# Two transformer layers on one core: a compact triangular inverse, column groups, a new order of the main stage, and norms and expert choice moved inside the first stage

## The chip, the cores and the metric

The kernel runs on one core of a Trainium2 chip. The time is the device time of one execution in microseconds (us). The engines are TensorE (PE), VectorE (DVE), ScalarE (ACT), GpSimd (POOL) and SyncE (SP), which issues the transfers. Each engine runs its own list of instructions in order; semaphores tie them together.

## What is computed

Everything is float32. `x` has 4 batches of 1024 tokens of width 128. Cut to what matters:

```python
xn = layernorm(x)
x = x + attn0(xn) + expert0(xn)      # 16 heads of 8, causal; per batch ONE of 8 experts, by mean(xn) @ Wr
xn = layernorm(x)
x = x + delta(xn) + moe(xn)          # 16 heads of 64; 16 experts of 176, 4 per token, and a shared one
# delta, per head and chunk of 64 tokens, with the state S (64x64) carried from chunk to chunk:
#   q, k, v from short convolutions + silu + projections; q, k of unit length; alpha, beta, gate by sigmoids
#   o = q S + (q k^T with decays, masked) v;  o = rmsnorm(o) * gate;  out = o @ Wo
#   for each token: S = S * a;  S = S + (b k)(v - k^T S)        -> a triangular solve per chunk
```

## The kernel before

`norm` (line 861) normalizes a batch on DVE, PE turns it (`norm_turn`, 426) and ACT copies it into `xnT`. In the first stage all four batches are normalized and turned, then all keys are made (`p_k`, 440), and then the attention runs over the batches: `project` (values, queries; 451, 455), `scores` (467), block maxima on DVE (`block_max`, 923), `maxima` (485), `scores_t` (498 to 504) with the exponentials on ACT (1490), `values` (519) with `read_out` (938) and `combine` on DVE. `choose` (DVE, with L534 on PE) finds the expert of each batch before the first read-out; POOL then fetches the expert's weights. The expert product follows (`hidden` 554, `back` 564), and while it runs each batch's second norm and `logits` (572). `gate(z)` (DVE, lines 1022 to 1088) chooses the experts per token for two batches at a time, `prepare` and `output_bias` add biases and scale `w_o`; `spread_weights` (606) transposes the routing weights, which go to DRAM (`cw_park`) and come back spread over partitions. `phase_end` closes the stage.

The main stage has 64 units: `place(u)` makes of a unit one tile of 128 tokens (two chunks of 64) and 8 of the 16 heads. Each engine's order is written out in a list (`PE_SLOT`, `DVE_SLOT`, `ACT_SLOT`, `POOL_SLOT`, from line 126): an entry is a step's name and a lag, and `walk` issues in slot s each step for unit s - lag. A segment `mix` is one of the 200 steps of the expert mixture (three in each slot, a fourth in every eighth): on PE two products of 512 columns (835, 838) and a down product (825) of the mixture step before; sigmoid on ACT (1452 to 1456), products on DVE (1409, 1413) and POOL (1847, times the routing weight).

A unit's steps, with the engine that does them: projections `q`, `k` (655), `au` (668), `v` (674) on PE; `ss` (681) sums the squares of q and k over each head: 8 products of a 128x128 weight by 2 columns; `cum` (688), its exponentials on ACT; `gx`, `qp`, `kp`, `km` on DVE (1172 to 1179); `la` (700) makes the products of a chunk, `mk` masks them; POOL scales (`lc`, 1808) and cuts two levels (`cm`, 1816, 1817). The inverse of the triangular 64x64 matrix of each head and chunk goes: `dc`, `dcp`, `tr` bring the 16x16 diagonal blocks together, `el` on POOL solves them (15 times L1832 and L1834), `ytc` (DVE, 1283 to 1289) spreads them and transposes, `um0` (ACT, 1654, 1656) makes the block diagonal matrices `Tm` and `Um`, and five calls of `each` on PE (626; 16 products of 64x64 by 64 columns each: p32, p32t, p32u, p64, p64u) join blocks of 16 to 32 and 32 to 64, with `pm1`, `pm2` on ACT (1668, 1674) and `tsub`, `usub`, `usub2` on DVE (1296, 1302, 1308) between them. The state: `ws` (751), `r` (DVE, 1323), `tw` (760), `y` (ACT, 1681), `su` (770), `sadd` (DVE, 1349), first for one chunk (0), then the other (1). The output: `oa` (779), `ob` (792), `oc`, `osq`, `orr`, `onn`, `on`, `ot` (800), `op` (808), `opa`.

PSUM banks 2 to 4 are taken in turn (`bank_turns`), banks 0 and 1 belong to `la`, `ws`, `oa`, banks 5 to 7 to the mixture.

Of the kernel before, what the change touches and what calls it, by code (L numbers as in the profile page):

```python
# [35 lines left out]
def constants():  # L36
# [11 lines left out]
    parts["two"] = (c[:, None] == np.arange(2)[None, :])  # L48
# [131 lines left out]
READ_OUT = {"lo": "loi", "bg": "bgx", "q": "qe", "k": "kt", "au": "lge", "v": "vb", "ss": "nx", "cum": "en", "la": "mk", "p32": "pm1", "p32t": "tsub",  # L180
# [23 lines left out]
class Memory:  # L204
# [18 lines left out]
def memory(nc, ctx, ins, out):  # L223
# [16 lines left out]
    m.wt = sb("wt", [P, 3, 3 * P])  # L240
# [66 lines left out]
    m.b2r = take(B, D)  # L307
# [26 lines left out]
    m.sq = take(R_SQ, 2, KH)  # L334
    m.lg = take(R_LG, KH)
# [12 lines left out]
    m.Cm = take(R_CM, 2, HH, BLK)  # L348
# [16 lines left out]
    m.nw = take(2, 2, HH)  # L365
# [44 lines left out]
def tensor_program(pe, m):  # L410
# [20 lines left out]
    for b in range(B):  # L431
        norm_turn(0, b)
# [394 lines left out]
    def mix(i):  # L827
# [11 lines left out]
        if i >= 1:  # L839
            down(i - 1)  # L840
# [1160 lines left out]
```

## Time and profile before

| | |
|---|---|
| median of 3 runs | 2439.73 us (2427.88 to 2441.15) |
| the profiled execution | 2440.41 us, span 2438.6 us |
| PE busy | 2186.7 us (90%) |
| DVE busy | 2006.5 us (82%) |
| POOL busy | 1418.4 us (58%) |
| ACT busy | 1300.0 us (53%) |
| mean granted TensorE clock | 0.960 of full speed |
| transfers | 102 MB, 42 GB/s on the mean |

A line of the profile names a line of the kernel, an engine, an operation, its output and input, the shape and a count. "Idle before" is how long the engine had nothing to do ahead of it, with what ended that. PE records overlap each other, since matmuls are pipelined: their durations add up to more than the time that they take, and the time between the starts of two groups is the better measure. A float32 product shows as two instructions.

### The profile page before, as it was taken

How to read it: one execution, taken by the hardware profiler on the slowest of the kernel's cores; microseconds unless marked ns; L12 is line 12 of the kernel's file. 1: busy time of each engine (PE TensorE's matmuls, PEld its weight loads, DVE VectorE, ACT ScalarE, POOL GpSimd, SP SyncE). 2: the span in 40 equal slices, each digit the busy share in tenths (PEclk: the TensorE clock that was granted, in tenths of full speed). 3: DMA queues.
4: the chain of work that ended last, by engine and by line, in shares of the span. 5: the costliest groups of instructions: out<-in, count | busy, mean ns of one | idle time of the engine just before them, and what ended most of it. 6: DMA issues, size and time to landing. Idle time of an engine off the chain costs nothing. (4 is left out here: it accounts for less than half of the span.)

```text
span 2438.6 us, 75722 instructions
## 1 busy us (share of the span) xinstructions
PE 2186.7 (90%) x29796; PEld 1574.8 (65%) x29796; DVE 2006.5 (82%) x4069; ACT 1300.0 (53%) x2578; POOL 1418.4 (58%) x2577
## 2 busy tenths in 40 slices
PE   5889558999999999999999999899999999999987
PEld 3666425666666666666666666676666666667766
DVE  5663667889898889889998989888988898898885
ACT  2223146565656565655565565556565656565542
POOL 0100017765766677756765777667665776567772
PEclk9889779999999999999999999999999999999998
DMA  3100021111111111111111111111111110111100
GB/s 114 23 2 18 0 65 61 41 41 47 47 47 38 48 40 47 35 51 47 48 38 47 48 43 44 39 47 47 47 38 47 47 46 29 51 48 47 36 13 6
DMA packets 61359, 102.00 MB, mean 42 GB/s; under 512 B 8958, under 2 KB 35518, under 8 KB 60863
## 3 DMA queue, kind: packets, MB, share of 16 engines
q1 hardware_dynamic: 60302, 94.79, 12.8%
q8 instruction: 239, 3.92, 0.7%
q0 software_dynamic: 704, 2.37, 0.4%
q14 instruction: 114, 0.93, 0.1%
HBM read 94.77 MB, written 2.36 MB: 40 GB/s over the span
## 5 line engine op out<-in xcount | busy, mean ns | idle before, releaser
L626 PEld LDWEIGHTS ps<-work 64*64 64x64 f32 x10240 | 347.2, 135 | 130.8 <-DVE work L1315 89.5
L626 PE MATMUL ps<-work 64*64 64x64 f32 x10240 | 382.6, 222 | 49.1 <-DVE work L1315 48.6
L1834 POOL TENSOR_TENSOR work<-work 128x120 f32<-128x120 f32 (+14 forms) x960 | 374.7, 390 | 75.2
L1832 POOL TENSOR_TENSOR work<-work 128x120 f32<-128x120 f32 (+14 forms) x960 | 334.1, 348 | 75.3
L1452 ACT ACTIVATE work<-ps 128x512 f32<-128x512 f32 x200 | 119.3, 597 | 391.7 <-PE ps L835 391.7
L1847 POOL TENSOR_TENSOR work<-work 128x512 f32<-128x512 f32 x176 | 236.2, 1342 | 129.2 <-DVE work L1413 129.2
L1793 POOL TENSOR_TENSOR work<-work 128x512 f32<-128x512 f32 x64 | 67.1, 1048 | 372.8 <-PE ps L751 372.8
L835 PE MATMUL ps<-xnT,wt 128*128 128x512 f32 x400 | 220.9, 635 | 11.4 <-DVE work L1409 11.4
L825 PE MATMUL ps<-work,wt 128*128 128x512 f32 x400 | 209.5, 606 | 6.7 <-POOL work L1847 6.5
L838 PE MATMUL ps<-xnT,wt 128*128 128x512 f32 x400 | 206.2, 597 | 0.0
L1454 ACT ACTIVATE work<-work,cst 128x512 f32<-128x512 f32 (+3 forms) x248 | 176.5, 712 | 8.0
L1409 DVE TENSOR_TENSOR work<-ps,work 128x512 f32<-128x512 f32 x200 | 136.8, 684 | 42.6 <-ACT work L1456 41.2
L1574 ACT ACTIVATE work<-ps,b_qk 128x256 f32<-128x256 f32 x256 | 107.0, 469 | 110.2 <-PE ps L655 110.1
L760 PE MATMUL ps<-work 64*64 64x64 f32 x2048 | 145.5, 222 | 19.8 <-DVE work L1323 15.2
L1456 ACT ACTIVATE work<-work 128x512 f32<-128x512 f32 (+3 forms) x248 | 153.8, 620 | 7.9
L760 PEld LDWEIGHTS ps<-work 64*64 64x64 f32 x2048 | 132.1, 138 | 31.6 <-issue 16.1
L825 PEld LDWEIGHTS ps<-work,wt 128*128 128x128 f32 x400 | 73.5, 191 | 112.4 <-issue 78.3
L1179 DVE TENSOR_TENSOR work<-work 128x512 f32<-128x512 f32 x192 | 143.8, 752 | 0.1
L1140 DVE SCALAR_TENSOR_TENSOR work<-xnT,small,work 128x256 f32<-128x256 f32 x144 | 139.6, 969 | 5.1
L681 PEld LDWEIGHTS ps<-cst,work 128*128 128x128 f32 x1024 | 124.2, 192 | 29.5 <-issue 29.1
L838 PEld LDWEIGHTS ps<-xnT,wt 128*128 128x128 f32 x400 | 77.7, 194 | 100.3 <-issue 88.3
L1413 DVE TENSOR_TENSOR work<-ps,work 128x512 f32<-128x512 f32 x176 | 121.8, 692 | 18.7 <-DVE work L1409 0.5
(243 smaller groups left out, 5079.1 us busy)
## 6 DMA issues: line engine op xcount, KB each, us to landing
wt<-in_w_mix SPq DMA_DIRECT2D x200, 192.0 KB, 2.4
work<-cw_park SPq DMA_DIRECT2D x64, 256.0 KB, 3.3
work<-cw_park SPq DMA_DIRECT2D x32, 224.0 KB, 3.2
work<-cw_park SPq DMA_DIRECT2D x32, 192.0 KB, 3.0
work<-cw_park SPq DMA_DIRECT2D x32, 160.0 KB, 2.8
work<-cw_park SPq DMA_DIRECT2D x32, 128.0 KB, 3.0
work<-cw_park SPq DMA_DIRECT2D x32, 96.0 KB, 2.8
xres<-in_x SPq DMA_DIRECT2D x4, 512.0 KB, 7.4
```

The lines of the kernel that those rows point to most:

```text
L626: ins = pe.matmul(out[q, h * 64:(h + 1) * 64], lhs[q, h, :], rhs[q, h, :], start=True, stop=True)
L760: ins = pe.matmul(out[q, h * 64:(h + 1) * 64], m.Um[q, u % R_UM, h, :], h8(m.V[:, u % R_V, :])[q, h, :], start=True, stop=True)
L825: pe.matmul(bank(7), m.wt[:, i % 3, 2 * P:3 * P], m.acts[:, i % 2, :], start=(it == 0), stop=(it == IT - 1)).then_inc(s["p_d"], 1)
L835: pe.matmul(bank(5), m.wt[:, i % 3, 0:P], xT(m, b, at, 512), start=True, stop=True).then_inc(s["p_g"], 1)
L838: pe.matmul(bank(6), m.wt[:, i % 3, P:2 * P], xT(m, b, at, 512), start=True, stop=True).then_inc(s["p_u"], 1)
L1140: ins = dve.scalar_tensor_tensor(z, m.xnT[:, b, at + k:at + k + GT], m.convw[:, c, k:k + 1], a, ALU.mult, ALU.add)
L1179: return dve.tensor_tensor(dst, src[:, :, t * P:(t + 1) * P], e, ALU.mult)
L1454: own.inc(act.activation(dst, dst, ACT.Ln, bias=one[0:dst.shape[0], :]))
L1456: act.activation(dst, dst, ACT.Exp, scale=-1.0).then_inc(s[signal], 1)
L1832: own.inc(pool.tensor_tensor(prod[:, :, 0:k, :], bc(Lsub[:, :, j + 1:16, j], 3, 4), bc(X16[:, :, j, :], 2, k), ALU.mult))
L1834: ins = pool.tensor_tensor(X16[:, :, j + 1:16, :], X16[:, :, j + 1:16, :], prod[:, :, 0:k, :], ALU.subtract)
L1847: pool.tensor_tensor(m.acts[:, i % 2, :], m.s_g[:, i % 2, :], m.cwB[:, i % 3, :], ALU.mult).then_inc(s["act"], 1)
```

## The change

First stage: x of batch 0 is loaded first. Only batches 0 and 1 are normalized ahead of the attention, with their keys; batches 2 and 3 are normalized, turned and given their keys inside the attention of batches 0 and 1. `choose` goes to batch 2. The bias additions and the scaling of `w_o` go from DVE to POOL. `gate` handles one batch at a time (four calls).

Main stage: the inverse is kept compact (`Tc`, `Uc`: 32 columns per head instead of 64 with zeros). `each` moves 32 columns; p32t, p64 and p64u use 32x32 blocks; p64 reads the masked matrix itself, so `cm` makes one level. `um0` falls; `tcm` (ACT) does the masks of `ytc`, `uct` (DVE) its second transposition, `uex` (ACT) spreads `Uc` to 64 columns for `tw`, `usub2` goes to ACT. `tw` writes the heads in turn to the two column halves, and `y` swaps them back. `ss` becomes 4 products of a 128x32 weight by 256 columns, in four column groups, followed by a copy (`ssc`, ACT) and two transposes (`sst`). `gx` goes to POOL, `nn` and `onn` have fewer operations, `el` is cut in three segments (4, 5 and 6 of its 15 steps). The down product runs two mixture steps behind, with 4 weight buffers; the group's end (`m_out`, `y_add`) is one step later. The orders of all four engines are new.

```diff
-    parts["two"] = (c[:, None] == np.arange(2)[None, :])
+    parts["two"] = (c[:, None] == np.arange(32)[None, :])
...
 PE_SLOT = (
...
+    ("oa", 6), ("p64", 5), ("su1", 6), ("lo", -1), ("bg", -2), ("ob", 6), ("ketr", 4), ("p32u", 5), ("mix", -5), ("ws0", 5), ("q", 1), ("p64u", 5),
+    ("v", 4), ("la", 3), ("mix", 0), ("tw0", 5), ("cum", 2), ("au", 1), ("ss", 2), ("mix", 0), ("su0", 5), ("sst", 2), ("k", 0), ("mix8", 7),
+    ("op", 8), ("ws1", 5), ("p32", 4), ("ot", 7), ("tw1", 5), ("p32t", 4),
 )
...
 POOL_SLOT = (
-    ("cm", 1), ("lc", 0), ("mix", -2), ("kex", 0), ("k0", 0), ("mix8", -2), ("mix", -1), ("el", 0), ("mix", -4), ("v2", 1),
+    ("ela", 2), ("mix8", 5), ("elb", 2), ("mix", 0), ("elc", 2), ("cm", 2), ("mix", -3), ("gx", 0), ("k0", 1), ("lc", 1), ("v2", 2), ("mix", -8),
+    ("kex", 0),
 )
...
+    pe.wait_ge(s["ld_c"], 16)
+    norm_turn(0, 0)
+    pe.wait_ge(s["ld_s"], 7 * 16)
+    keys(0)
     project(0)
+    norm_turn(0, 1)
+    keys(1)
...
         for hp in range(HP):
             values(b, hp)
+            if b + 2 < B and hp == 0:
+                norm_turn(0, b + 2)
+            if b + 2 < B and hp == 2:
+                keys(b + 2)
...
-                ins = pe.matmul(out[q, h * 64:(h + 1) * 64], lhs[q, h, :], rhs[q, h, :], start=True, stop=True)
+                ins = pe.matmul(out[q, h * 32:(h + 1) * 32], lhs[q, h, :], rhs[q, h, :], start=True, stop=True)
...
-            for hp in range(HPH):
-                ins = pe.matmul(out[:, 8 * a + 2 * hp:8 * a + 2 * hp + 2], m.sq[:, u % R_SQ, a, hp * P:(hp + 1) * P], C("two"), start=True, stop=True)
+            for y in range(2):
+                k = 32 * (2 * a + y)
+                ins = pe.matmul(out[k:k + 32, 0:2 * P], C("two"), m.sq[:, u % R_SQ, a, 2 * y * P:(2 * y + 2) * P], start=True, stop=True)
...
-        each(out, m.Um[:, u % R_UM], m.Pm).then_inc(s["p_2"], 1)
+        pe.wait_ge(s["uc"], u + 1)
+        for h in range(HH):
+            for lo_ in low_rows:
+                ins = pe.matmul(out[lo_, h * 32:(h + 1) * 32], m.Uc[lo_, u % R_UC, h, :], m.Pm[lo_, h, 0:32], start=True, stop=True)
+        ins.then_inc(s["p_2"], 1)
...
-        each(out, m.Cm[:, u % R_CM, 1], m.Tm[:, u % R_TM]).then_inc(s["p_4"], 1)
+        for h in range(HH):
+            for lo_, hi_ in zip(low_rows, high_rows):
+                ins = pe.matmul(out[hi_, h * 32:(h + 1) * 32], m.Lc[lo_, u % R_LC, h, 32:64], m.Tc[lo_, u % R_TC, h, :], start=True, stop=True)
+        ins.then_inc(s["p_4"], 1)
...
-            ins = pe.matmul(out[q, h * 64:(h + 1) * 64], m.Um[q, u % R_UM, h, :], h8(m.V[:, u % R_V, :])[q, h, :], start=True, stop=True)
+            to = each_chunk[(c + h) % 2]
+            ins = pe.matmul(out[to, h * 64:(h + 1) * 64], m.Um[q, u % R_UM, h, :], h8(m.V[:, u % R_V, :])[q, h, :], start=True, stop=True)
...
-        if i >= 1:
-            down(i - 1)
...
+        if i >= 2 and not (it == 2 and g > 0):
+            down(i - 2)
...
         norm(1, b)
-        if b == B - 2:
-            prepare()
-            gate(0)
-    gate(1)
-    output_bias(B - 1)
+        if b >= 1:
+            gate(b - 1)
+    gate(B - 1)
...
+    def uex(u):
+        act.wait_ge(s["usub"], u + 1)
...
+            act.activation(m.Um[:, u % R_UM, :, 32 * z:32 * z + 32], m.Uc[:, u % R_UC], ACT.Copy, scale=C("half_of")[:, z:z + 1]).then_inc(s["uex"], 1)
```

## Rows read from the trace of the kernel before

**Rows 1.** The page: the span, and each engine's busy time, share and instructions.

```profile
span 2438.6 us, 75722 instructions
...
PE 2186.7 (90%) x29796; PEld 1574.8 (65%) x29796; DVE 2006.5 (82%) x4069; ACT 1300.0 (53%) x2578; POOL 1418.4 (58%) x2577
```

**Rows 2.** Busy us of PE, PEld, DVE, ACT, POOL by stretch; granted clock; DMA.

```profile
500.00:2300.00 1800.00, 1693.08 (x23812) 1210.46 (x23810) 1585.82 (x3081) 1064.21 (x2139) 1221.14 (x2225) 0.99 0.15 45
1296.00:1329.00 33.00, 28.99 (x398) 19.99 (x398) 26.15 (x52) 15.19 (x30) 18.41 (x37) 0.92 0.17 51
```

**Rows 3.** PE in order of time, two slots: start us, us, line, operation, count, idle before.

```profile
1324.10 2.08 PE L674 MATMUL ps<-w_v,work 128*128 128x512 f32 x2 [2.61 <-DVE work L1349]
...
1332.40 1.14 PE L760 MATMUL ps<-work 64*64 64x64 f32 x16
1333.47 1.16 PE L688 MATMUL ps<-cst,work 128*128 128x128 f32 x8
...
1339.79 0.68 PE L770 MATMUL ps<-work 64*64 64x64 f32 x16
1340.40 1.13 PE L668 MATMUL ps<-w_au,work 65*128 65x512 f32 x2
...
1348.85 1.84 PE L681 MATMUL ps<-cst,work 128*128 128x2 f32 x16
1350.56 0.63 PE L800 MATMUL ps<-cst,work 128*128 128x128 f32 x4
...
1357.51 1.15 PE L626 MATMUL ps<-work 64*64 64x64 f32 x32
1358.59 1.12 PE L674 MATMUL ps<-w_v,work 128*128 128x512 f32 x2
```

**Rows 4.** PE in order of time, first layer and start of the main stage.

```profile
14.06 1.94 PE L426 MATMUL ps<-cst,work 128*128 128x128 f32 x8 [14.06 <-DVE work L888]
...
48.77 1.14 PE L467 MATMUL ps<-work 32*128 32x512 f32 x8 [0.95 <-DVE work L915]
...
96.93 2.05 PE L519 MATMUL ps<-work 128*64 128x18 f32 x64
...
104.26 0.64 PE L485 MATMUL ps<-cst,work 128*32 128x128 f32 x16 [2.14 <-DVE work L932]
...
297.93 1.97 PE L426 MATMUL ps<-cst,work 128*128 128x128 f32 x8 [24.05 <-DVE work L888]
...
320.98 3.58 PE L606 MATMUL ps<-cst,work 128*16 128x128 f32 x16 [16.01 <-DVE work L1088]
330.23 1.94 PE L635 MATMUL ps<-xnT,small 128*64 128x256 f32 x4 [5.67 <-POOL work L1775]
```

**Rows 5.** DVE's lines, 500 to 2300 us: count, busy us, mean ns, idle before.

```profile
L1286 DVE TENSOR_SCALAR work<-work,cst 128x128 f32<-128x128 f32 x112 | 98.8, 922 | 2.0
...
L1174 DVE TENSOR_TENSOR work<-work 128x8 f32<-128x8 f32 x56 | 59.8, 1067 | 1.9
...
L1349 DVE TENSOR_TENSOR work<-work,ps 128x256 f32<-128x256 f32 x106 | 44.1, 416 | 27.7 <-PE ps L770 27.7
...
L1308 DVE TENSOR_TENSOR work<-work,ps 128x512 f32<-128x512 f32 x56 | 36.3, 649 | 0.0
L1172 DVE COPY work<-work 128x8 f32<-128x8 f32 x55 | 35.4, 643 | 0.0
...
L1232 DVE TENSOR_TENSOR work<-work 128x8 f32<-128x8 f32 x56 | 20.5, 365 | 0.0
```

**Rows 6.** The same view for POOL (two lines) and ACT (one).

```profile
L1817 POOL TENSOR_TENSOR work<-work,cst 128x512 f32<-128x512 f32 x56 | 71.8, 1282 | 0.0
...
L1834 POOL TENSOR_TENSOR work<-work 128x96 f32<-128x96 f32 x56 | 39.1, 698 | 4.4
...
L1644 ACT COPY work<-work 128x256 f32<-128x256 f32 x56 | 22.1, 395 | 13.5 <-POOL work L1808 13.5
```

**Rows 7.** DVE in order of time, the first normalization.

```profile
7.83 1.64 DVE L868 BATCH_NORM_STATS2 small<-xres 128x6 f32<-128x128 f32 x8 [6.15 <-DMA xres<-in_x]
```

More of the change, by code:

```diff
@@ L126 @@
 PE_SLOT = (
-    ("k", 2), ("su0", 6), ("au", 2), ("ws1", 6), ("p32u", 5), ("mix8", 2), ("lo", 0), ("p32t", 5), ("op", 9), ("bg", -1), ("mix", 0), ("ss", 3),
-    ("ot", 8), ("oa", 6), ("tw1", 6), ("ob", 6), ("p64", 5), ("la", 3), ("su1", 6), ("q", 1), ("p64u", 5), ("v", 4), ("ws0", 5), ("mix", 2),
-    ("ketr", 4), ("tw0", 5), ("cum", 2), ("mix", 1), ("p32", 4),
[3 rows of a table added]
 )
 DVE_SLOT = (
[3 rows of a table removed]
+    ("tsub", 6), ("kp", 4), ("sg1", 7), ("km", 4), ("sadd1", 7), ("clip", 3), ("dcp", 5), ("tr", 5), ("bgx", -1), ("usub", 6), ("kec", 5), ("qp", 4),
+    ("r0", 6), ("cvm", -2), ("mix", 1), ("cv", -2), ("vb", 5), ("onn", 8), ("mix", 2), ("on", 8), ("sg0", 6), ("nn", 4), ("mk", 4), ("mix8", 8),
+    ("sadd0", 6), ("ytc", 5), ("nx", 3), ("vn", 5), ("uct", 5), ("r1", 6), ("opa", 9), ("orr", 7), ("mix", -5),
 )
 ACT_SLOT = (
-    ("oc", 10), ("pm2", 9), ("csA", 2), ("osq", 10), ("qe", 5), ("mix", 6), ("um0", 8), ("dc", 7), ("bgs", 3), ("y0", 9), ("mix", 5), ("ep", 6),
-    ("em", 6), ("pm1", 8), ("ke_", 5), ("lge", 5), ("sq", 6), ("loA", 3), ("onl", 10), ("mix8", 5), ("mix", 3), ("lgl", 5), ("ote", 11), ("y1", 9),
-    ("nl", 6),
+    ("y0", 2), ("osq", 3), ("ep", -1), ("lge", -2), ("em", -1), ("ssc", -1), ("mix", -9), ("lgl", -2), ("mix8", 4), ("tcm", 1), ("ke_", -3),
+    ("pm1", 1), ("y1", 2), ("ote", 4), ("pm2", 1), ("onl", 3), ("dc", 0), ("csA", -6), ("loA", -5), ("oc", 2), ("mix", -3), ("uex", 1), ("bgs", -6),
+    ("nl", -1), ("qe", -3), ("usub2", 1), ("sq", -2), ("mix", -4),
 )
 POOL_SLOT = (
-    ("cm", 1), ("lc", 0), ("mix", -2), ("kex", 0), ("k0", 0), ("mix8", -2), ("mix", -1), ("el", 0), ("mix", -4), ("v2", 1),
+    ("ela", 2), ("mix8", 5), ("elb", 2), ("mix", 0), ("elc", 2), ("cm", 2), ("mix", -3), ("gx", 0), ("k0", 1), ("lc", 1), ("v2", 2), ("mix", -8),
+    ("kex", 0),
 )
@@ L176, in routed @@
     return i // IT * ROUTED + min(i % IT + 1, ROUTED)
-READ_OUT = {"lo": "loi", "bg": "bgx", "q": "qe", "k": "kt", "au": "lge", "v": "vb", "ss": "nx", "cum": "en", "la": "mk", "p32": "pm1", "p32t": "tsub",
+READ_OUT = {"lo": "loi", "bg": "bgx", "q": "qe", "k": "kt", "au": "lge", "v": "vb", "ss": "ssc", "sst": "nx", "cum": "en", "la": "mk", "p32": "pm1", "p32t": "tsub",
             "p32u": "usub", "p64": "pm2", "p64u": "us2", "ketr": "kec", "ws0": "r0", "ws1": "r1", "tw0": "y0", "tw1": "y1", "su0": "st0", "su1": "st1",
@@ L334, in memory @@
     m.sq = take(R_SQ, 2, KH)
+    m.ssT = take(256)
     m.lg = take(R_LG, KH)
@@ L728, in p64u @@
         pe.wait_ge(s["usub"], u + 1)
-        each(out, m.Pm, m.Um[:, u % R_UM]).then_inc(s["p_5"], 1)
+        for h in range(HH):
+            for lo_, hi_ in zip(low_rows, high_rows):
+                ins = pe.matmul(out[lo_, h * 32:(h + 1) * 32], m.P2[hi_, h, :], m.Uc[hi_, u % R_UC, h, :], start=True, stop=True)
+        ins.then_inc(s["p_5"], 1)
     def ketr(u):
@@ L991, in vector_program @@
     spread(1)
-    choose()
     for b in range(B):
-        xs = m.xres[:, b * TT:(b + 1) * TT, :]
-        own.inc(dve.tensor_tensor(xs, xs, bc(m.pbb, 1, TT), ALU.add))
+        if b + 2 < B:
+            own.wait()
+            norm(0, b + 2)
+        if b == 2:
+            choose()
         for hp in range(HP):
@@ L1061, in gate @@
         own.wait()
-        for n in range(n0, n0 + NT // 2):
+        for n in range(n0, n0 + TT):
             own.inc(dve.max(m.top8[:, n, :], m.ra[:, n, :]))
@@ L1680, in y @@
             act.wait_ge(s[f"p_su{c}"], u)
-        act.copy(m.Y[q], bank(m.bank[f"tw{c}", u])[q]).then_inc(s[f"y{c}"], 1)
+        for z in range(2):
+            ins = act.copy(h8(m.Y)[q, z::2, :], h8(bank(m.bank[f"tw{c}", u]))[slice(64 * ((c + z) % 2), 64 * ((c + z) % 2) + 64), z::2, :])
+            if z == 0:
+                own.inc(ins)
+            else:
+                ins.then_inc(s[f"y{c}"], 1)
     def oc(u):
@@ L1766, in pool_program @@
                 pool.wait_ge(s[f"ld_w{a}"], 16)
+    pool.wait_ge(s["v_bd"], 4 * B)
+    for b in range(B):
+        xs = m.xres[:, b * TT:(b + 1) * TT, :]
+        own.inc(pool.tensor_tensor(m.b2r[:, b, :], m.b2r[:, b, :], m.pbb, ALU.add))
+        own.wait()
+        pool.tensor_tensor(xs, xs, bc(m.b2r[:, b, :], 1, TT), ALU.add).then_inc(s["x2"], 1)
     for b in range(2, B):
```

421 lines of the change are left out of this document (228 added, 193 removed), and 7 rows, old and new, of tables (DVE_SLOT, SEMAPHORES).

## The prediction

> **What bounds the kernel now.** I read the page's engine totals first: TensorE (PE) is busy 90% of the span and VectorE (DVE) 82% [rows 1]. The busy time by stage then tells where. The first 330 us are the first layer and the routing; the first matmul of the main stage starts at 330.23 [rows 4]. From there to the end of the span at 2438.6 us [rows 1] are 2108 us, and they hold 64 units of work in one pipeline. In the steady stretch 500 to 2300 us 56 units pass (each line that runs once per unit has x56 [rows 5]), so a unit, which I call a slot, takes 1800 / 56 = 32.14 us. Of it PE is busy 1693.08 / 56 = 30.23 us, DVE 28.32, ACT 19.0, POOL 21.8 [rows 2]. PE sits idle 32.14 - 30.23 = 1.91 us per slot. DVE's many short instructions leave gaps between them that are not counted as busy (a chain of waits on its own results), about 1 us per slot, so DVE has hardly 3 us to spare either: two engines near their limit that wait for each other in order. PE sets the slot; the first thing to ask of each edit is what it takes off PE in the steady slot, the second whether the other three queues can follow the faster PE.
>
> **How PE's price is read.** Matmul records overlap, so I take the time from one group's start to the next one's start where both stand [rows 3]. A call of `each` (16 products of 64x64 weights by 64 columns, 32 instructions) takes 1358.59 - 1357.51 = 1.08 us alone, and 1.0 with a neighbour of its kind; I use 1.04. Five such calls make the solve (p32, p32t, p32u, p64, p64u). `tw0` takes 1333.47 - 1332.40 = 1.07, `su0` 1340.40 - 1339.79 = 0.61, `ss` 1350.56 - 1348.85 = 1.71, and the four 128x128 transposes behind it (`ot`) 0.63 with their tail.
>
> **The main stage, part by part, per slot.**
>
> Compact inverse, p32 and p32u: the columns go from 64 to 32, the weights stay 64x64. What sets a short product's time is seen in the first layer: L519 has 128x64 weights and 18 or fewer columns, and 64 of its instructions take 2.05 us [rows 4], 1.0 per 32 without the tail, two column halves in turn. That is what 64 columns cost here too, so the weight load of 64 columns already sets the pace (31 ns per instruction with two tiles in turn, 62 ns within a tile). Halving the moved columns therefore gains nothing: 0. Bounds: nothing gained, or half of 1.04 each if streaming set it after all (-1.04 for both).
>
> p32t, p64, p64u: 32x32 weights, 32 columns, two tiles. `ss` shows a 128-wide load at 1.71 / 16 = 107 ns per instruction, L519 a 64-wide one at 62 ns. On that line 32 wide is about 40 ns, and 16 instructions per tile take 0.64 us. Bounds: 0.5 (half of 1.0) and 1.04 (no gain). Gain 3 x (1.04 - 0.64) = 1.20.
>
> `tw`: the same 16 products, but the output alternates between two column halves. That is just the pattern of `su` (one row half, columns in turn), 0.61 against 1.07. Gain 2 x 0.46 = 0.92. Bounds 0.8 to 1.0.
>
> Column groups in `ss`: eight loads of 128x128 weights that move 2 columns become four products of 256 columns with 128x32 weights, in four column groups. L485 is the same shape (128x32 weights, column groups of 32, twice the products at half the columns) and takes 0.64 us [rows 4]; gain 1.71 - 0.64 = 1.07. Added: two transposes `sst`, 0.28. Net 0.79. Bounds: 1.0 gained, or 0.8 lost if the four groups ran one after another at 0.56 us each (half of the 1.12 that the 512 columns of L674 take [rows 3]). The ScalarE copy `ssc` that `sst` waits for lies under a whole mixture place and `su0` (over 3 us of PE work), so I cost it at nothing; were it bare it would be about 0.9 us.
>
> Sum on PE: 1.20 + 0.92 + 0.79 = 2.91, so 30.23 - 2.91 = 27.3 us of work per slot.
>
> Down product two steps behind: its matmul is the same; it removes PE's wait for POOL's product at the mixture's end, which is mostly covered in the steady slot already. With it the group's end (`m_out`, `y_add`) moves one mixture step later. That matters: once in eight slots PE waits 2.61 us for DVE's state addition and then runs at a granted clock of 0.92 over the 33 us around it, against 0.99 on the whole [rows 2, 3]: the two products of L674 take 2.08 us there, at the lower of the clock's two levels (1.2 GHz), and 1.12 at the higher (2.4 GHz). I count it among the stalls.
>
> **The other queues per slot.** DVE loses `gx` (L1172, L1174, 0.64 + 1.07), the two masks L1286 (98.8 / 56 = 1.76), `usub2` (0.65), half the columns of `tsub` and `usub` (they are as L1308 before, 0.65, and as L1349 after, 0.42; near 0.5 together) [rows 5], about 0.8 of the scaling `nn` (seven small operations, of which L1232 is the longest, become five) and 0.2 of `onn`: 5.7 in all, so 22.6. ACT gains two copies for the masks, the extraction, `ssc`, split copies in `pm1` and `y`, and `usub2` (some 11 more of 0.3 to 0.4, by L1644 [rows 6]), and loses the four of `um0` (0.45 each) and the two whole copies of the `pm` steps: about +1.3, so 20.3. POOL loses one level of `cm` (L1817, 1.28 [rows 6]) and gains three small `gx` operations (0.75): 21.3, with 2.4 of gaps (30 forms of L1832 and L1834 with 4.4 us of idle each over 56 slots [rows 6]). So against 27.3 on PE stand 22.6, 20.3 and 23.7: DVE is no longer a second limit, POOL is somewhat nearer to being one. The triangular solve in three pieces (ela, elb, elc) costs POOL nothing and lets a mixture product and others pass between its 30 dependent operations.
>
> What is late next? I laid the new order of PE out by the times above. The loop through the state has 6.4 us between `ws0` and `tw0`, 5.3 to `su0`, 2.7 to `ws1`, then 1.6 to `tw1` and 2.3 to `su1`. A handoff with a 0.7 us operation needs about 1.1 to 1.3, so `ws1`-`r1`-`tw1` is tight. So is p32-`pm1`-p32t: `ot` and `tw1`, 1.17 us, cover two ScalarE operations of 0.4 and the handoffs, so some 0.2 us stay bare in each slot; before, `k`, `su0`, `au` and `ws1`, 3.3 us, lay there. With DVE relieved I take 1.0 us of stall for the 1.91 of now (bounds 0.3 and 2.5). Slot: 27.3 + 1.0 = 28.3. Gain 3.84 x 64 = 246 us. Filling and draining the pipeline: four mixture places now run ahead of the first unit, each bound by its chain and not by PE, but they leave the last slots shorter; 0, within 15 either way.
>
> **The first 330 us.** Now all four norms, then all keys come before the first attention; its first scores start at 48.77 [rows 4]. After, only two norms stand ahead, x arrives first instead of third in the queue (it is used at 7.83 now [rows 7]; I estimate 3.5 us earlier from what is queued ahead of it), and keys of batch 0 are made while batch 1 is normed: norm 6.2 (14.06 - 7.83, [rows 4, 7]) to 10.7, transposes and copies to 13.3, keys to 17, values and queries to 21, transposes and keys of batch 1 to 27.5. Gain 21. The other two norms and keys go into the attention of batches 0 and 1: the norm lies under DVE's idle time while PE and ACT make the transposed scores, but the 2.7 us of transposes and keys on PE, with a handoff, do not; 2 x 3.5 = 7 back. The expert choice moves to batch 2 at the same price. Net 14.
>
> The end of this stage is on DVE: PE waits 24.05 us for norm and gate, then 16.01 for the second gate [rows 4], some 15.6 of it the gate itself. A gate per batch has half the elements but the same instructions; I estimate 11.4. The first two fit between PE's products; after the last norm two remain, 23 us, with logits hidden. Bias additions leave DVE (some 9 us, to POOL, which idles there). Laid out so, the last weight is ready 16 us earlier. Both together 30 us (bounds 15 and 45).
>
> **Sum.** The profiled execution took 2440.41 us for a span of 2438.6, and the median of three runs is 2439.73, so I use the profiled one as it is: 2440.4 - 246 - 30 = 2164.
>
> **A rule against the change.** The small products' price above is an estimate off a line between two rows; no row has 32-wide weights with 32 columns. The Trainium skill (TensorEngine Tiling (Array Packing), Instruction Overhead) says that each matmul has some 60 cycles of overhead and that one should not tile along a dimension that is already small. The equal times of 18 and 64 columns in [rows 3, 4] agree with it. By it all five calls would stay at 1.04; this is rival A, priced from rows below.
>
> **Rivals.**
> A, small products stay at today's time (they are bound per instruction, not by the load's width): the 1.20 is not gained, 77 us, 2241. For it: p32 shows no gain either by my own reading. Against: 128-wide and 64-wide loads differ (107 and 62 ns per instruction), so the width does count.
> B, the queues don't follow: stall stays at 1.9 to 2.5 because POOL and ACT have more to do in a shorter slot: +58 to +96 us, 2222 to 2260.
> C, better than forecast: stall near 0.3 and products with 32 columns bound by streaming: 1.4 us less per slot, 2074.
> D, slower than before: idle in each slot that costs PE its clock. The price is on record: 2.61 us of wait and (0.99 - 0.92) x 33 = 2.3 us of lost clock [rows 2, 3], 4.9 together. One in every slot gives 27.3 + 4.9 = 32.2 and 2164 + 3.9 x 64 = 2414, faster by 1%; two (p32t behind `pm1`, `tw1` behind `r1`) give 37.1 and 2727. It decides from 32.14 + 30 / 64 - 27.3 = 5.3 us lost per slot.
>
> **How the numbers follow.** Forecast 0.60, A 0.12, B 0.15, C 0.08, D 0.05 (0.02 of it with one loss per slot). The predicted time is the forecast's, 2164. Its own bounds: stall 0.3 to 1.6 and the first stage 15 to 45 give 2105 to 2220. The range reaches into A, B and most of C: 2090 to 2250. Faster by over 0.5% (about what a measurement of this kernel can tell from no change) 0.95, within 0.5% 0.02, slower 0.03.
>
> **What would show it.** In the changed profile: the slot in the steady stretch near 28.3 us; the small solves 0.64 us from start to start against 1.04 for p32; `tw` at 0.61; `ss` at 0.64; DVE below 23 us busy per slot; PE idle near 1 us, ended by `pm1`'s and `r1`'s lines; the first scores near 28 us, the first matmul of the main stage near 300. What would make it wrong: PE idle above 2 us per slot, or a granted clock below 0.97 in the steady stretch.

## The result and the profile after

| | before | changed |
|---|---|---|
| median | 2440.03 us (2427.88 to 2441.15) | **2180.26 us** (2174.51 to 2185.73) |
| ratio | 1 | 0.8948 [0.8925, 0.897] |
| profiled execution | 2440.41 us | 2174.51 us |

The forecast was 2164, inside 2090 to 2250. The total hides two misses that cancel each other, so the parts have to be read one by one.

The page of the changed kernel, beside [rows 1]:

```profile
span 2172.7 us, 75277 instructions
...
PE 2030.7 (93%) x29412; PEld 1372.2 (63%) x29412; DVE 1676.5 (77%) x3539; ACT 1392.5 (64%) x2962; POOL 1381.6 (64%) x2725
```

PE's share rises from 90 to 93% though it has 156 us less to do; DVE's falls from 82 to 77%, and those of ACT and POOL rise to 64%. The steady stretch (busy us of PE, PEld, DVE, ACT, POOL; clock), beside [rows 2]:

```profile
500.00:2000.00 1500.00, 1482.42 (x22704) 984.85 (x22703) 1240.64 (x2490) 1099.36 (x2382) 1127.88 (x2263) 0.99 0.17 51
```

DVE's lines that run once per unit are there 54 times in it, so a slot takes 1500 / 54 = 27.78 us. Of it PE is busy 27.45, DVE 22.97, ACT 20.36 and POOL 20.89. PE is idle 0.33 us per slot, where it was 1.91. A count of 54 is whole slots only: one more or less in the stretch would move the 27.78 by 0.5 us, so the steady slot is known to a few tenths.

PE in order of time, one slot of the changed kernel, beside [rows 3]:

```profile
1101.32 1.12 PE L641 MATMUL ps<-work 64*64 64x32 f32 x32
1102.37 1.12 PE L873 MATMUL ps<-xnT,wt 128*128 128x512 f32 x2
...
1112.30 0.68 PE L796 MATMUL ps<-work 64*64 64x64 f32 x16
1112.91 1.16 PE L711 MATMUL ps<-cst,work 128*128 128x128 f32 x8
...
1114.86 0.64 PE L697 MATMUL ps<-work,cst 128*32 128x256 f32 x8
1115.43 1.12 PE L873 MATMUL ps<-xnT,wt 128*128 128x512 f32 x2
...
1118.20 0.68 PE L806 MATMUL ps<-work 64*64 64x64 f32 x16
1118.81 0.44 PE L704 MATMUL ps<-cst,work 128*128 128x128 f32 x2
1119.09 1.03 PE L670 MATMUL ps<-work,w_k 128*128 128x256 f32 x4
...
1126.27 0.69 PE L738 MATMUL ps<-work 32*32 32x32 f32 x32
1126.89 1.15 PE L815 MATMUL ps<-work 64*64 64x64 f32 x32
```

From start to start: `each` with 32 columns (L641) 1.05 us, `tw` (L796) 0.61, `ss` (L697) 0.57, `sst` (L704) 0.28, the 32x32 level (L738) 0.62. The sum had 1.04, 0.61, 0.64, 0.28 and 0.64 for them.

What ended PE's idle time in the steady stretch (line, releaser, us in total, times, longest):

```profile
PE ps L753 <- DVE work L1311: 9.5, 15, 0.7
PE ps L785 <- ACT work L1730: 3.0, 2, 1.8
```

L753 is p64, which waits for `tsub` (L1311). Neither p32t (L738) behind `pm1` nor `tw1` (L796) behind `r1` is there, the two places that were named as tight. The 2.61 us wait of once in eight slots [rows 3] is gone: before, the time from one `la` to the next grew to 36 or 37 us once in eight; now, in the steady stretch, it is 30.2 to 30.5 where a fourth mixture place stands and 33.3 twice. Both slots of 33.3 us contain a stretch of lower clock (0.87 on the mean of the 40 us around each; the first row below shows one). The second row below is the same kernel in another execution (the repeat, under the experiments): PE is idle just as long in the 40 us, and the clock does not fall.

```profile
715.00:755.00 40.00, 39.16 (x516) 25.33 (x516) 30.51 (x60) 26.00 (x59) 31.53 (x66) 0.87 0.15 48
```

```profile
715.00:755.00 40.00, 39.14 (x554) 24.96 (x552) 33.53 (x67) 30.17 (x67) 32.44 (x66) 1.00 0.17 48
```

PE at the front and where the main stage starts, beside [rows 4]:

```profile
26.39 1.14 PE L467 MATMUL ps<-work 32*128 32x512 f32 x8 [0.83 <-issue]
...
174.89 8.94 PE L564 MATMUL ps<-xnT,work 128*128 128x512 f32 x16 [0.49 <-DVE work L977]
...
269.90 1.97 PE L428 MATMUL ps<-cst,work 128*128 128x128 f32 x8 [11.19 <-DVE work L927]
...
282.06 1.88 PE L616 MATMUL ps<-cst,work 128*16 128x128 f32 x8 [5.52 <-DVE work L1115]
293.09 1.88 PE L616 MATMUL ps<-cst,work 128*16 128x128 f32 x8 [9.16 <-DVE work L1115]
301.96 2.04 PE L873 MATMUL ps<-xnT,wt 128*128 128x512 f32 x2 [6.99 <-DMA wt<-in_w_mix]
...
307.07 1.10 PE L873 MATMUL ps<-xnT,wt 128*128 128x512 f32 x2 [1.71 <-DVE work L1415]
...
335.46 1.03 PE L670 MATMUL ps<-work,w_k 128*128 128x256 f32 x4
...
367.29 1.10 PE L723 MATMUL ps<-work 64*64 64x128 f32 x32 [0.29 <-DVE work L1199]
```

First scores at 26.39 (48.77 before), main stage from 301.96 (330.23 before). L564 at 174.89 is the start of the expert product, L428 at 269.90 the last norm's turning, each L616 the spreading of routing weights behind a gate. Then eight mixture places follow each other some 4 us apart, mostly waiting for DVE's product of the one before (L1415), ahead of the first unit's first projection (335.46), and seven more ahead of the first `la` at 367.29, 65.3 us into the stage; in the kernel before, seven places started ahead of `la`, which came at 366.88, 36.7 us in. The spans differ by 265.9 us, and that splits so:

| stretch | before | changed | difference |
|---|---|---|---|
| to the first matmul of the main stage | 330.23 | 301.96 | -28.3 |
| from there to the first `la` | 36.7 | 65.3 | +28.6 |
| first to last `la` (63 slots) | 1999.4 | 1731.8 | -267.6 |
| last `la` to the end | 72.3 | 73.6 | +1.3 |

### The profile page after: what moved, and what is told of

It reads as the page before. It is cut to its first block, busy times and chain, and to the rows that moved or that the text cites. A ratio compares the mean times of both kernels' runs of the same rounds, so it can differ in the third digit from the quotient of the medians.

```text
span 2172.7 us, 75277 instructions
## 1 busy us (share of the span) xinstructions
PE 2030.7 (93%) x29412; PEld 1372.2 (63%) x29412; DVE 1676.5 (77%) x3539; ACT 1392.5 (64%) x2962; POOL 1381.6 (64%) x2725
## 4 chain that ended last, share of the span: by engine, by line
PE 68%; POOL 13%; DVE 10%; issue 5%; ACT 3%; DMA 0%; DVEq 0%; POOLq 0%; ACTq 0%
PE ps L873 7%; PE ps L861 6%; PE ps L876 6%; POOL work L1905 5%; PE ps L641 5%; POOL work L1903 4%; PE ps L670 4%; PE ps L796 3%; PE ps L806 3%; PE ps L815 2%; PE ps L711 2%; PE ps L785 2%; PE ps L689 2%; PE ps L723 2%; PE ps L753 2%
## 5 line engine op out<-in xcount | busy, mean ns | idle before, releaser
L1905 POOL TENSOR_TENSOR work<-work 128x120 f32<-128x120 f32 (+14 forms) x960 | 348.6, 363 | 75.2
L1903 POOL TENSOR_TENSOR work<-work 128x120 f32<-128x120 f32 (+14 forms) x960 | 317.8, 331 | 71.1
L1918 POOL TENSOR_TENSOR work<-work 128x512 f32<-128x512 f32 x176 | 244.3, 1388 | 52.1 <-DVE work L1419 52.1
L873 PE MATMUL ps<-xnT,wt 128*128 128x512 f32 x400 | 227.4, 651 | 19.3 <-DVE work L1415 12.3
L1415 DVE TENSOR_TENSOR work<-ps,work 128x512 f32<-128x512 f32 x200 | 136.7, 684 | 107.2 <-ACT work L1462 107.1
L1880 POOL TENSOR_TENSOR work<-work 128x512 f32<-128x512 f32 x64 | 83.9, 1311 | 208.2 <-PE ps L753 208.2
L876 PE MATMUL ps<-xnT,wt 128*128 128x512 f32 x400 | 209.0, 604 | 0.0
L641 PE MATMUL ps<-work 64*64 64x32 f32 x4096 | 158.7, 226 | 16.8 <-ACT work L1672 14.8
L641 PEld LDWEIGHTS ps<-work 64*64 64x64 f32 x4096 | 145.0, 142 | 31.2 <-issue 31.2
L1720 ACT COPY work<-ps 64x256 f32<-64x256 f32 x256 | 93.6, 366 | 61.2 <-PE ps L796 58.0
L1288 DVE STREAM_TRANSPOSE work<-work 128x1024 f32<-128x1024 f32 x64 | 127.4, 1990 | 2.2
L1332 DVE TENSOR_TENSOR work<-work,ps 64x512 f32<-64x512 f32 x128 | 87.6, 684 | 47.7 <-PE ps L785 46.0
L796 PEld LDWEIGHTS ps<-work 64*64 64x64 f32 x2048 | 72.7, 139 | 58.9 <-issue 57.1
```

The source lines that it names most:

```text
L641: ins = pe.matmul(out[q, h * 32:(h + 1) * 32], lhs[q, h, :], rhs[q, h, :], start=True, stop=True)
L796: ins = pe.matmul(out[to, h * 64:(h + 1) * 64], m.Um[q, u % R_UM, h, :], h8(m.V[:, u % R_V, :])[q, h, :], start=True, stop=True)
L873: pe.matmul(bank(5), m.wt[:, i % 4, 0:P], xT(m, b, at, 512), start=True, stop=True).then_inc(s["p_g"], 1)
L876: pe.matmul(bank(6), m.wt[:, i % 4, P:2 * P], xT(m, b, at, 512), start=True, stop=True).then_inc(s["p_u"], 1)
L1415: dve.tensor_tensor(z, bank(5), z, ALU.mult).then_inc(s["m1"], 1)
L1903: own.inc(pool.tensor_tensor(prod[:, :, 0:k, :], bc(Lsub[:, :, j + 1:16, j], 3, 4), bc(X16[:, :, j, :], 2, k), ALU.mult))
```

## The experiments

All times are medians; each ratio is to the kernel before on the same chip. That kernel took 2434.38 us beside three of the runs (`nx` earlier, the six operations behind `qp`, `su1` ahead of p64) and 2439 to 2440 us beside all others, so differences of 5 us between these groups mean little. "The changed kernel" is 2180.26 us, and once more, run beside the first experiments:

> The changed kernel itself, beside its variants: 2180 us, a slot of 27.78 us in the steady stretch. It is the yardstick for the runs that undo one part.

Measured: 2176.94 us, ratio 0.894 [0.8918, 0.8963]. So 3 us between two sets of runs mean nothing. Its steady stretch has the same PE work and idle time as the first execution, and a printed clock of 1.00 instead of 0.99:

```profile
500.00:2000.00 1500.00, 1482.50 (x22709) 985.02 (x22710) 1236.09 (x2497) 1101.78 (x2385) 1129.41 (x2268) 1.00 0.17 51
```

**Do 32 columns instead of 64 gain anything?**

```diff
-                ins = pe.matmul(out[q, h * 32:(h + 1) * 32], lhs[q, h, :], rhs[q, h, :], ...)
+                n = 64 if h < HH - 1 else 32
+                ins = pe.matmul(out[q, h * 32:h * 32 + n], lhs[q, h, :], flat[q, h * 32:h * 32 + n], ...)
```

> The changed kernel with p32 and p32u moving 64 columns again instead of 32 (the second 32 are written over by the next head's product; the last head moves 32). My theory: a 64-wide weight load sets the pace, so halving the columns gained nothing: a call stays at 1.04-1.05 us and the time within 10 us of the changed kernel's. Rival (streaming set it, or load and streaming add up): each call grows by 0.2 to 0.4 us, 25 to 50 us in all, 2205 to 2230.

Measured: 2171.38 us, 0.8912 [0.8886, 0.8939]; the interval overlaps that of the repeat above. PE of this kernel:

```profile
1121.16 1.12 PE L643 MATMUL ps<-work 64*64 64x64 f32 x32
1122.21 0.66 PE L838 MATMUL ps<-cst,work 128*128 128x128 f32 x4
```

1.05 us with 64 columns, as with 32. The halved columns are worth nothing on PE.

**`tw` in one column half again.**

```diff
-            to = each_chunk[(c + h) % 2]
-            ins = pe.matmul(out[to, ...
+            ins = pe.matmul(out[q, ...
```

`y` on ACT reads the one half accordingly.

> The changed kernel with tw writing all heads to one column half again. My theory (two column halves in turn let two products run beside each other): tw0 and tw1 go from 0.61 to 1.04-1.07 us each, the slot from 27.8 to 28.7, and 64 slots cost 59 us more, so 2239 us. Rival (the gain is hidden by other queues, since tw stands in the chain of the state, or other engines set the slot): less than 20 us more, under 2200. Rival (tw1 longer also delays su1 and the chain by more than its own length): over 2260.

Measured: 2205.32 us, 0.9053 [0.903, 0.9075]: 25 us and 28 us above the two medians of the changed kernel, not 59. The stretch of this kernel, and the first lines of its waits:

```profile
500.00:2000.00 1500.00, 1496.35 (x22329) 1012.49 (x22328) 1197.44 (x2455) 1072.69 (x2349) 1098.82 (x2228) 1.00 0.17 50
```

```profile
PE ps L785 <- ACT work L1729: 3.2, 2, 2.0
```

`tw` does take its 0.46 us more, twice per slot (1.07 from start to start). But the waits for `tsub` are gone, and PE is busy 99.8% of the stretch at a clock of 1.00. From `la` to `la` a slot is 27.90 us against 27.49, 0.41 more: 0.92 of work, less 0.26 of idle (1.17% of 27.49 against 0.24% of 27.90). The 0.25 that is left is open. The clock can be only a part of it at most: it is printed as 1.00 here, but as 0.99 and 1.00 in the two executions of the changed kernel, with the same idle time. So the 0.92 us that the change takes off PE's work here was worth 0.41; 0.26 of the rest had turned into waiting for the solve's chain, and the remainder has no shown cause.

**`ss` in its old form** (8 products of 2 columns per tile, read by DVE, no `ssc`, no `sst`).

```diff
-            for y in range(2):
-                k = 32 * (2 * a + y)
-                ins = pe.matmul(out[k:k + 32, 0:2 * P], C("two"), m.sq[..., 2 * y * P:(2 * y + 2) * P], ...)
+            for hp in range(HPH):
+                ins = pe.matmul(out[:, 8 * a + 2 * hp:8 * a + 2 * hp + 2], m.sq[..., hp * P:(hp + 1) * P], C("two")[:, 0:2], ...)
...
-        act.copy(m.ssT, bank(m.bank["ss", u])[:, 0:2 * P]).then_inc(s["ssc"], 1)
```

> The changed kernel with the old form of ss: eight 128x128 weights moving 2 columns, no copy and no transposes behind it. My theory: PE work per slot grows by 1.71 - 0.57 - 0.28 = 0.86 us, 55 us in all, 2235 us. Rival (the round by ScalarE costs waits that the old form doesn't have): less, 2180 to 2215; then sst waits would have shown, and the trace of the changed kernel has none, so I hold it unlikely.

Measured: 2310.7 us, 0.9484 [0.9443, 0.9524]: 130 us more, over twice the forecast of its work. Its waits, PE around k's projection, and DVE at the same time:

```profile
PE ps L670 <- issue: 56.8, 50, 2.1
```

```profile
1114.30 1.84 PE L696 MATMUL ps<-cst,work 128*128 128x2 f32 x16
...
1120.44 1.10 PE L670 MATMUL ps<-work,w_k 128*128 128x256 f32 x4 [1.00 <-issue]
```

```profile
1119.48 0.42 DVE L1352 TENSOR_TENSOR work<-work,ps 128x256 f32<-128x256 f32 x1 [1.62 <-PE ps L801]
...
1120.14 0.12 DVE L1234 TENSOR_SCALAR work<-ps 128x8 f32<-128x8 f32 x1
```

In every slot PE waits about 1 us ahead of k's projection. The profile names no releaser, but `bank_turns` does: k's product takes the bank that `ss` has left, and in this form its reader is `nx` on DVE (L1234), issued behind `sadd0` (L1352), which waits for `su0` (L801). k starts 0.1 us after `nx` has ended. So the copy `ssc` does more than feed the transposes: it frees a bank early, in this order of DVE.

**The same, with `nx` two places earlier on DVE.**

```diff
-    ("sadd0", 6), ("ytc", 5), ("nx", 3), ("vn", 5), ...
+    ("nx", 3), ("sadd0", 6), ("ytc", 5), ("vn", 5), ...
```

> The changed kernel with the old form of the sums of squares (8 products of 2 columns per tile, no turning back, 2310.7 us before), but DVE reads their bank one place earlier, ahead of the addition of the state and of the turning of the output, instead of behind both. Theory 1: of the 2.04 us a slot that the old form cost, 0.99 us are TensorE's work (1.84 us against 0.57 and 0.28 us) and the rest is TensorE waiting, ahead of k's projection, for that bank, whose reader is now the busy DVE; with the earlier reading the wait of 1.0 us ahead of k's projection goes and the time is 2225 to 2250 us. Theory 2: the wait at k's projection has another cause (the bank's reader is not late); then the time stays between 2295 and 2315 us.

Measured: 2262.27 us, 0.9288 [0.9254, 0.9322], and of the wait is left:

```profile
PE ps L670 <- issue: 7.2, 6, 1.5
```

Reading the bank earlier takes 48 us off the 130, so the copy was not the only way to free it. The 82 us that stay are 12 above the expected end: the work (0.99 x 64 = 63), and a clock of 0.97 in the steady stretch instead of 0.99 to 1.00:

```profile
500.00:2000.00 1500.00, 1487.76 (x22005) 1026.61 (x21997) 1154.06 (x2374) 1037.30 (x2224) 1065.95 (x2144) 0.97 0.16 49
```

What lowered the clock is open. It was not more idle time: PE is idle 12.2 us here, less than the 17.6 of the changed kernel.

**Is DVE's load what held the kernel before?** In the kernel before, `gx` goes to POOL and `nn`, `onn` get their shorter forms; nothing else changes.

```diff
-DVE: ("gx", 5) with its three small operations
+POOL: ("gx", -1), the same three operations
...
-        own.inc(dve.tensor_tensor(w, y, y, ALU.mult))
+        own.inc(dve.tensor_tensor(z, mx, y, ALU.mult))
```

> The kernel before, with only VectorE relieved: gx on GpSimd (behind k0, for the next unit), nn and onn in the shorter form. PE's work is that of before. VectorE loses about 1.8 + 0.9 = 2.7 us per slot. Theory (PE's 1.91 us of idle per slot before the change came from VectorE near its limit): PE idle falls to about 1, the slot from 32.14 to 31.2, 60 us faster, 2380. Rival (the idle came from the order of the steps and their chains, so relief alone does nothing): within 15 us of the kernel before.

Measured: 2437.69 us, 0.9996 [0.9981, 1.0011]: nothing. The stretch of the kernel before, as a base, with what PE waits for there, and the same of the experiment:

```profile
500.00:2000.00 1500.00, 1408.13 (x19869) 1008.08 (x19868) 1325.98 (x2575) 885.46 (x1778) 1016.73 (x1861) 0.99 0.15 44
```

```profile
PE ps L626 <- DVE work L1315: 38.7, 35, 1.6
...
PE ps L674 <- DVE work L1349: 15.6, 6, 2.6
```

```profile
500.00:2000.00 1500.00, 1401.48 (x19896) 1002.22 (x19897) 1228.42 (x2298) 887.59 (x1782) 1046.43 (x2006) 1.00 0.15 44
```

```profile
PE ps L626 <- DVE work L1310: 42.9, 29, 1.6
PE ps L760 <- DVE work L1318: 17.1, 18, 1.2
```

DVE is busy 97.6 us less in the stretch, and PE is idle 98.5 us where it was 91.9. The waits did change: the long one for the state addition (L1349) is gone, and with it the lost clock, but waits of `tw` for `r` (L1318) came in its place. So DVE's load alone was not what held PE. That it was the place of the steps in DVE's order is the reading that is left; no run here changes that order alone. `gx` also got a place in POOL's order, which is part of what this run tests.

**Load on DVE in the changed kernel.** Six 128x128 operations on scratch data behind `vn`.

```diff
+        for z in range(6):
+            own.wait()
+            own.inc(dve.tensor_tensor(m.bvb, C("ident"), C("cum_mid"), ALU.mult))
```

> The changed kernel with six extra operations on VectorE per slot (128x128 products of constants into a scratch, about 0.27 us each, 1.8 us with their gaps), which nothing waits for. Theory (VectorE has over 4 us to spare per slot after the change, PE sets the slot, and the fall of the stall from 1.9 to 0.33 us came from relieving VectorE): most of it hides, but queued behind it are mk, r and sadd; slot 27.8 to 28.3, 0 to 35 us more. Rival (VectorE still shares the bound): the whole 1.8 us per slot, 115 us more, 2295.

Measured: 2459.95 us, 1.0071 [1.0052, 1.009]: 280 us more, slower than the kernel before; neither expectation came near. The stretch, the wait and DVE's order:

```profile
500.00:2000.00 1500.00, 1433.37 (x19227) 965.54 (x19228) 1116.65 (x2380) 937.00 (x2019) 930.10 (x1911) 0.86 0.14 44
```

```profile
PE ps L796 <- DVE xres L1402: 63.5, 40, 2.8
```

```profile
1122.59 2.69 DVE L1268 TENSOR_TENSOR small<-cst 128x128 f32<-128x128 f32 x6
...
1125.67 0.69 DVE L1335 TENSOR_TENSOR work<-work,ps 64x512 f32<-64x512 f32 x1
1126.39 0.29 DVE L1402 TENSOR_TENSOR xres<-xres,ps 128x128 f32<-128x128 f32 x1
```

```profile
1126.73 0.68 PE L796 MATMUL ps<-work 64*64 64x64 f32 x16 [1.33 <-DVE xres L1402]
```

The six take 2.69 us and push `r1` (L1335) and `opa` (L1402) back. `tw1` (L796) waits for both: it multiplies what `r1` writes, and it takes the bank that `opa` reads. `opa` ends last and is therefore the one that the profile names, but `r1` ends only 0.32 us before it (1126.36 and 1126.68), and so it is at each of the 40 waits. So the bank is 0.3 us of this wait, and the delayed link of the state's chain would have made the rest without it. A slot is 32.06 us from `la` to `la`, 4.57 more than in the changed kernel. Idle is 1.42 us of it (4.44% of 32.06), 1.1 more than without the load; the other 3.5 are PE's own instructions, longer at a granted clock of 0.86: part of them run at the lower of its two levels (1.2 GHz against 2.4).

**The same six operations behind `qp`**, where DVE waits for PE's `ws0`.

> The changed kernel with the same six extra 128x128 operations on DVE per slot as in the run that put them behind the scaling of v (there 2460 us, TensorE waiting for the output addition behind them), but now behind the multiplication of q by its decay, where DVE waits some 2.8 us for TensorE's first state product in every slot of that run's timeline. Theory 1: what costs is the place, a late reader of a bank of PSUM that TensorE wants next, not DVE's load; then the same 2.5 us a slot fall into a wait and the time stays within 25 us of the changed kernel, 2175 to 2205 us, with the granted clock of TensorE at 0.98 or more between 500 and 2000 us. Theory 2: DVE's load counts (25.5 of 27.8 us busy a slot would then be too full); the time is 2295 us or more wherever the operations stand.

Measured: 2226.81 us, 0.9146 [0.9114, 0.9178]: 47 us above the changed kernel, and 233 below the run with the same operations elsewhere.

```profile
500.00:2000.00 1500.00, 1450.84 (x22086) 959.45 (x22088) 1306.44 (x2751) 1073.43 (x2322) 1109.18 (x2206) 0.99 0.17 50
```

```profile
PE ps L723 <- DVE work L1335: 26.3, 26, 1.2
PE ps L873 <- DVE work L1418: 17.6, 14, 1.3
```

DVE is busier than in any other run of the new order (24.7 us in a slot of 28.34), and the clock stays. The 25 us that theory 1 allowed were too few: the pause was filled to its end, so `r0` came late for `la`'s bank, and a mixture product was late too. The place makes the larger part of the 280 us, then, and the load the smaller. That the place costs through a bank's reader, as theory 1 has it, this run does not show: it moves the six away from `r1` and from `opa` alike.

**Load on POOL.** Five such operations behind `v2`.

> The changed kernel with five extra operations on GpSimd per slot (128x128 products, some 0.4 us each, about 2.2 us with gaps), behind v2. Theory (GpSimd has 27.8 - 20.9 - gaps of 2.4 = 4.5 us to spare): 0 to 25 us more. Rival (GpSimd is the second limit, as its solve, its scaling and its mixture products are all waited for): 1 us or more per slot, over 64 us, 2245 or more.

Measured: 2302.39 us, 0.9419 [0.9388, 0.9449]: 122 us more. PE's waits:

```profile
PE ps L641 <- ACT work L1672: 22.3, 33, 0.8
PE ps L753 <- DVE work L1311: 19.4, 28, 0.7
PE ps L861 <- POOL work L1921: 10.7, 15, 0.8
```

They are spread over the chain of the solve (from POOL's `el` through `tcm` on ACT to p32) and the mixture's own product. The clock is 0.96. POOL, busy 75% in the changed kernel, has next to no room in its order; whether that is its load or this place I did not part, as I did for DVE.

**The mixture's stream five places later**, so that fewer mixture places stand ahead of the first unit.

```diff
-PE: ... ("mix", -5), ("ws0", 5)      +PE: ... ("mix", 0), ("ws0", 5)
-DVE: ... ("orr", 7), ("mix", -5)     +DVE: ... ("orr", 7), ("mix", 0)
-ACT: ... ("ssc", -1), ("mix", -9)    +ACT: ... ("ssc", -1), ("mix", -4)
-POOL: ... ("v2", 2), ("mix", -8)     +POOL: ... ("v2", 2), ("mix", -3)
```

> The changed kernel with the mixture stream that ran five slots ahead shifted back by five slots on all four engines (PE lag -5 to 0), so that no mixture place stands ahead of the first unit. In the changed kernel the first product of a chunk (la of unit 0) comes 65.3 us after the main stage's start, before the change after 36.7. Theory 1 (the places ahead of the first unit are bound by their own chain, about 4 us each, and are what made the filling longer): the first la comes after about 45 us, the last slots get 2 to 3 us longer each, net 5 to 20 us faster, 2160 to 2175. Theory 2 (the filling is bound by the unit's own chain, not by the mixture): no change within 5 us. Theory 3 (what is gained ahead is lost behind, as the last slots are bound by PE): first la earlier by 20 us, total the same.

Measured: 2164.33 us, 0.8867 [0.8852, 0.8882], clear of both intervals of the changed kernel: 13 to 16 us faster. Its first `la`, and its waits:

```profile
348.92 1.10 PE L723 MATMUL ps<-work 64*64 64x128 f32 x32 [0.29 <-DVE work L1199]
```

```profile
PE ps L753 <- DVE work L1311: 5.0, 7, 0.7
```

`la` starts 18.4 us earlier than in the changed kernel (367.29), with ten mixture places ahead of it and not fifteen. The last `la` stands 74.4 us before the end, against 73.6, so the longer last slots of theory 1 do not show.

**And `su1` ahead of p64**, on top of that.

```diff
-    ("oa", 6), ("p64", 5), ("su1", 6), ("lo", -1), ...
+    ("oa", 6), ("su1", 6), ("p64", 5), ("lo", -1), ...
```

> The kernel with the mixture's stream shifted by five slots' places (2164.3 us), and TensorE's second state update set ahead of the second 64-wide level of the solve, so that DVE's subtraction ahead of that level has 0.7 us more. Theory 1: the waits for that subtraction are all that TensorE still loses in a slot (5 us in 54 slots there), and the clock lost with them comes back: 2150 to 2163 us. Theory 2: those waits only move to the next level of the solve, and the time stays within 6 us of 2164; later links of the chain becoming late would give 2175 us or more.

Measured: 2154.54 us (2150.09 to 2158.99), 0.885 [0.8816, 0.8884]. The waits for `tsub` fall from 5.0 to 1.7 us and all of PE's idle time in the stretch from 8.5 to 6.0, but the interval overlaps that of the run before, so the gain of this step alone is open. It has the lowest median here, 22 to 26 us below those of the changed kernel:

```profile
PE ps L753 <- DVE work L1311: 1.7, 7, 0.2
```

## Why the prediction held, and where it did not

**PE's work per slot: right.** 27.3 predicted, 27.45 measured. p32 and p32u gain nothing (1.05, and the run with 64 columns says the same). The 32x32 calls take 0.62, estimated 0.64 off a line between a 128-wide and a 64-wide load: 16 instructions per tile in 0.62 us are 39 ns each, against 66 ns at 64 wide. Rival A is out. The Trainium skill (TensorEngine Tiling (Array Packing), Instruction Overhead) has a fixed overhead per matmul as the reason not to tile a small dimension; here the pace of these float32 products followed the width of the weights, and smaller tiles paid. The rows of the kernel before part the width from the height: 128x64 weights cost 62 ns per instruction [rows 4], much as 64x64 do. `tw` came at 0.61 as forecast (the prediction gives it 16 products; it has 8, in 16 instructions, and the price was read off the whole group, so the sum stands), `ss` 0.57 for 0.64, `sst` 0.28.

**The other queues' sums: right in size, wrong as an argument.** DVE 22.97 (22.6 predicted), ACT 20.36 (20.3), POOL 20.89 (21.3). But I argued "with DVE relieved" the stall falls. Relieving DVE alone in the kernel before changed nothing, and the same load on DVE cost 47 or 280 us by its place. The busy share did not say how much a queue could take.

**The stall of 1.0 us: too much.** It was 0.33, at the lower bound of 0.3. I had named p32-`pm1`-p32t and `ws1`-`r1`-`tw1`; neither shows a wait. The one that does, p64 behind `tsub`, I had not named. What made the stall smaller is not shown: relief of DVE alone did not, and the new order was not tried by itself. The step is worth (1.0 - 0.33) x 64 = 43 us. With the 0.15 us more of work, the slot came to 27.78 and not 28.3: 4.36 x 64 = 279 us in place of 246.

**Filling and draining: 0 within 15 was wrong.** The main stage gained 2108.4 - 1870.7 = 237.7 us, so 279 - 237.7 = 41 us were given back at its ends. 28.6 of it stands ahead of the first `la`: fifteen mixture places start there, eight of them ahead of the first projection, bound by their chain (sigmoid, DVE's product) at 4 us and more for some 3 us of PE work each. I had counted four ahead of the first unit, and taken their lateness as paid back at the end. Shifting the stream back brought 13 to 16 us of it home. Of the other 12 us, 1.3 stand behind the last `la`; 11 are no loss of their own but the difference between 64 steady slots (279) and the 267.6 us that the table has between the first and the last `la`, 63 slots of which the first and last are shorter in both kernels.

**The first 330 us: sum right, parts shifted.** 28.3 us predicted as 30. The start of the expert product moved from 194.24 (L554 there) to 174.89 (L564), 19.4 us and not 14; routing gained the other 8.9 and not 16, though one gate takes 293.09 - 282.06 = 11.0 us, close to the 11.4 estimated. From the last norm's turning to the last spreading of weights it took 320.98 - 297.93 = 23.05 us before [rows 4] and takes 293.09 - 269.90 = 23.19 now: the two short gates there cost what stood there before, and nearly all of routing's gain lies ahead of the last norm, where PE's wait fell from 24.05 to 11.19 us.

**The group's end: right.** The long wait once in eight slots is gone, as forecast. I did not try the down product with one step of distance in this order, so whether the two steps or the new order removed it is open. In the kernel before, with DVE relieved and neither of the two, the wait for L1349 was gone as well.

**Rival C** came half true: the stall fell to its 0.3, but the 32 columns gained nothing. Its price was also added up wrongly: 0.7 us less stall and 1.04 for p32 and p32u alone are 1.74 per slot and not 1.4, which is 2053 us and not 2074.

**Rival D** did not happen, but its mechanism exists: [rows 2, 3] gave 2.3 us of lost clock for a wait of 2.61, and the run with DVE loaded behind `vn` lost 3.5 us per slot to the clock for 1.4 of idle. A price per us of idle does not hold, though: the kernel before with DVE relieved is idle 98.5 us of the stretch at a clock of 1.00, the loaded one 66.6 us at 0.86. D's point of decision is 31.74 + 30 / 64 = 32.2 us per slot in the measure from `la` to `la`. The loaded run stood at 32.06, just short of it, and still ended 0.7% slower than the kernel before, as the longer filling had used up what the first stage gained (its first `la` comes at 366.03, against 366.88).

**The sum.** Predicted 276 us off the span, measured 265.9. The slot gave (28.3 - 27.78) x 64 = 33 us more than forecast, the ends took 41 that the forecast did not have, the first stage gave 2 less. By the table's own stretches the same comes out as 267.6 - 246 = 22 us more from the slots and 28.6 + 1.3 = 30 us taken by the ends. So the nearness of 2164 to the profiled 2174.5 is luck in part: two misses of 20 to 40 us with opposite signs; the stall lay within its bounds (0.3 to 2.5), the filling outside (within 15).

## What to carry to other kernels

With an engine 99% busy, work taken off it need not be worth its own length: 0.92 us of `tw` was worth 0.41 us per slot, while the old form of `ss`, 0.99 us longer, cost 1.3 us per slot even with its bank read early. Look for the chain that is late next before the work is cut further. Read a PSUM bank's reader as part of the bank's next user: an early reader, be it a cheap copy or a reading step moved forward, can be worth more than it costs. When a wait has two ends close together, look at both before one is blamed: the profile names the one that came last. Whatever runs ahead of a pipeline's first unit runs at its chain's pace, so count those places and price them by the chain.

## What the hardware showed that I had not expected

- The same six DVE operations (2.7 to 2.8 us per slot) cost 0.85 us of slot in one place (28.34, clock 0.99) and 4.57 in another (32.06, clock 0.86). Most of the second is clock, not waiting.
- More work on PE can cost less than it takes: with 0.92 us more per slot the slot grew by 0.41 us, since 0.26 us of idle time went; what made up the remaining 0.25 is open.
- Idle time in sum did not tell the granted clock. In the same 1500 us PE was idle 98.5 us at 1.00 (kernel before, DVE relieved), 66.6 at 0.86 (six operations behind `vn`) and 12.2 at 0.97 (old `ss`, `nx` earlier). Two executions of one kernel, idle alike from 715 to 755 us, had 0.87 and 1.00 there.
- A 32x32 float32 product of 32 columns takes 39 ns per instruction in a tile, a 64x64 one 66 ns, with 32 or with 64 columns alike.
